# First-layer aggregation of a graph network: gathered rows scaled on ScalarE, one-hots of 64 columns by one compare

## The chip, the cores and the metric

The kernel runs on one core of a Trainium2 chip. Its time is the device time of one launch in microseconds (us), with all data in the chip's main memory at the start and the result there at the end. Before the change it is 4425.1 us, the median of three runs (4424.49 to 4427.12). Five engines work side by side, each through its own instructions in order, and meet by semaphores: TensorE (matrix products, PE), VectorE (DVE), ScalarE (ACT), GpSimd (POOL) and SyncE (SP), which here issues loads.

## The reference

Two layers of a graph network with 6250 nodes of 256 numbers and 206250 directed edges, sorted by their target. The first layer is the one that the change touches:

```
h   = relu(layernorm(x))                                    # 6250 x 256
L0  = h @ W_self + segment_sum((h @ W_nb)[src] * w[:, None], dst) + bias
x   = x + L0
h   = relu(layernorm(x))
x   = x + L1(h, src, dst, edge_attr_4, edge_attr_16)         # radial network, gather, products, segment_sum
```

Since the product with W_nb is linear, the kernel sums rows of h per target first and multiplies by W_nb afterwards. The radial network of L1 (16 numbers an edge to 64, 64, 64, each with silu) does not depend on nodes; the kernel computes it while the first layer runs.

## The kernel before, in words

**Tiling.** The edges are cut into 202 units of 1024 (`NU`), each of two halves `j` of 4 groups (`G`) of 128 edges. A group's 128 edges lie on the 128 partitions. Units alternate between two sets of buffers, `s` = 0 and 1.

**A unit of the first layer.** GpSimd gathers rows of h by source index, one indirect transfer for each group (L462), into `rows_g`, part of the tile `work`. VectorE subtracts the unit's first target from the targets (`rel`, L485) and makes eight one-hots (L500): column c of group q holds the edge's weight where `rel` equals c, else 0. As the edges are sorted, a unit's targets lie in a window of `WU` = 128 consecutive nodes. TensorE multiplies (function `sums`, L632): the gathered rows, 128 edges by 128 of the 256 features, are the loaded (stationary) operand, the one-hot is streamed through, and the 16 products of a unit add up in one PSUM bank, features on partitions and window nodes on columns. Each fp32 product is two passes in the profile. VectorE adds the window to the accumulator `acc` (L582).

**The radial network beside it.** For the same unit TensorE computes z1 (L657), z2 (L664) and z3 (L670) and ScalarE the silu of each: r1 (L697), r2 (L700), r3 (L705). ScalarE also starts the store of r3 to main memory (`r_tab`, L690). A transpose on TensorE (L621) and a copy on VectorE (L598) bring in the edge attributes.

**Self product.** The first 49 rounds of two units (`tile_part`) also carry x and h tiles in and compute h @ W_self + bias on TensorE (L643 to L649).

**What sets the order.** Each engine's program is written out by hand and goes through a loop over rounds. TensorE's order within a unit is z1, sums of half 0, transpose for the next unit, z2, self product (if any), sums of half 1, z3. ScalarE's is r1, r2, store, r3. `S["got"][s][j]` counts landed gathers, `S["hot"][s]` one-hots, `S["summed"][s][j]` sums of a half; GpSimd may overwrite a buffer when the sums that read it are counted. SyncE (`load_units`, L420 on) loads indices when the gathers of two units earlier have landed, and targets (L427), weights (L427) and edge attributes (L430) when their last user is done.

**Second layer.** Gathers of another table (also L462), scalings on ScalarE (L941), products on VectorE, products of a diagonal operand (L956) and sums (L969 to L972) on TensorE with windows of `W` = 32 nodes. It is not changed.

If one unit's targets don't fit into the window, the kernel repeats the layer's whole loop with shifted windows; with these edges (33 a node on average, so some 31 nodes a unit) it is passed once.

Of the kernel before, what the change touches and what calls it, by code (L numbers as in the profile page):

```python
# [8 lines left out]
ALU = mybir.AluOpType  # L9
# [17 lines left out]
ETAIL = E - (NU - 1) * 2 * SC  # L27
ROUNDS = NU // 2
SROWS = NSC // 4
WU = 128  # L30
W = 32

T = 50
# [22 lines left out]
def build(nc, x, src, dst, attr16, attr4, weight, w_self, w_nb, bias, w_up0, w_up1, m1, m2, m3, m4,  # L56
# [41 lines left out]
    with ExitStack() as ctx:  # L98
# [3 lines left out]
        def sem(name):  # L102
            return ctx.enter_context(nc.semaphore(name))
# [274 lines left out]
        x1s = work[:, 7168:8704].rearrange("p (j v g c) -> p j v g c", j=2, v=3, g=G)  # L378
        y = work[:, 8704:8960].rearrange("p (g c) -> p g c", g=G)
        onehot = mlp[:, :].rearrange("p (s k a w) -> p s k a w", s=2, k=8, a=5)  # L380
        hot_u = work[:, 8192:10240].rearrange("p (s k w) -> p s k w", s=2, k=8)
        rel = work[:, 10496:10504]
        idx = work[:, 10504:10520].bitcast(I32).rearrange("p (s k) -> p s k", s=2)
        dsti = work[:, 10520:10536].bitcast(I32).rearrange("p (s k) -> p s k", s=2)
# [93 lines left out]
        def hot_steps(dve, S, u, use, s, layer):  # L478

            def step_rel():  # L480
                dve.wait_ge(S["edge"][s], use * 32 + 32)
                if layer == 0:
                    dve.wait_ge(S["hot"][1 - s], use + s)
                base = (bc(base_f[:, ds(u * 2, 1)], 2, G).to_broadcast([P, 2, G]), bc(base_f[:, ds(u * 2, 2)], 2, G))[layer]
                nc.vector.tensor_tensor(rel.rearrange("p (j g) -> p j g", j=2), dsti[:, s, :].rearrange("p (j g) -> p j g", j=2),  # L485
                                        base, ALU.subtract).then_inc(S["rel"], 1)

            def step_eq(gu):
                if layer == 0:
                    return  # L490
                dve.wait_ge(S["rel"], gu + 1)
                dve.wait_ge(S["summed"][s][1], use)
                nc.vector.tensor_tensor(onehot[:, s, :, 4, :], bc(win[:, 0:W], 1, 8), bc(rel, 2, W), ALU.is_equal).then_inc(S["eq"], 1)

            def step_hot(gu):
                if layer == 0:
                    dve.wait_ge(S["rel"], gu + 1)
                    dve.wait_ge(S["summed"][s][1], use)
                    for q in range(8):
                        last = nc.vector.tensor_scalar(hot_u[:, s, q, :], win_ps, rel[:, q:q + 1], wgt[:, s, q:q + 1],  # L500
                                                       ALU.is_equal, ALU.mult)
                    last.then_inc(S["hot"][s], 1)
                else:
                    dve.wait_ge(S["eq"], gu + 1)
                    for j in range(2):
                        v = sh[:, s, 16 * j:16 * j + 16].rearrange("p (k a) -> p k a", a=4)
                        last = nc.vector.tensor_tensor(onehot[:, s, 4 * j:4 * j + 4, 0:4, :], bc(onehot[:, s, 4 * j:4 * j + 4, 4, :], 2, 4),  # L507
                                                       bc(v, 3, W), ALU.mult)
                    last.then_inc(S["hot"][s], 1)

            return step_rel, step_eq, step_hot
# [21 lines left out]
        def row_of(tab, u):  # L533

            return tab[ds(u, 1), :, :].rearrange("o p n -> (o p) n")

        tile_in = sem("tile_in")
        tile_tp = sem("tile_tp")
        tile_ht = sem("tile_ht")
# [4 lines left out]
        with nc.Block() as block:  # L544
            @block.sync
            def _(sp):
                def load_tile(k, pz):

                    sp.wait_ge(tile_x1, pz * NT + k)
                    if isinstance(k, int):  # L550
                        sp.dma_start(xt_in[0:LAST, :], x[k * P:N, :]).then_inc(tile_in, 16)
                    else:
                        sp.dma_start(xt_in, x[ds(k * P, P), :]).then_inc(tile_in, 16)
                    sp.dma_start(ht_in, h_tab[ds(k * P, P), :]).then_inc(tile_in, 16)

                load_units(sp, 0, S, ((dsti, dst_u), (wgt, w_u)), 
                           lambda u, s: [(attr[:, s, :].rearrange("p (j n) -> p j n", j=2), unit_of(a16_u, u))], [S["hot"]], load_tile)

            @block.gpsimd
            def _(pool):  # L560
# [54 lines left out]
            @block.tensor  # L615
            def _(pe):
                def turn(s, use, gu):

                    pe.wait_ge(S["rad"][s], use * 16 + 16)
                    pe.wait_ge(at_ready, gu)  # L620
                    nc.tensor.transpose(ps[:, 0, 0:P], attr[:, s, :], ident[:, :]).then_inc(S["rad_used"][s], 1)  # L621

                def sums(s, j, k, use):

                    pe.wait_ge(S["got"][s][j], k * (16 * G) + 16 * G)
                    if j == 0:
                        pe.wait_ge(S["hot"][s], use + 1)
                        pe.wait_ge(S["added"][s], use)
                    for g in range(G):
                        q = j * G + g  # L630
                        for half in range(2):
                            mm = nc.tensor.matmul(ps[:, 6 + s, half * WU:(half + 1) * WU], rows_g[:, s, q, half * P:(half + 1) * P],  # L632
                                                  hot_u[:, s, q, :], start=(q == 0 and half == 0), stop=(q == 7 and half == 1))
                    mm.then_inc(S["summed"][s][j], 1)

                def tile_part(k, s):

                    done = pz * NT + k
                    if s == 0:
                        pe.wait_ge(tile_in, done * 32 + 32)  # L640
                        pe.wait_ge(tile_x1, done)
                        for b in range(2):
                            mm = nc.tensor.transpose(ps[:, 4, b * P:(b + 1) * P], ht_in[:, b * P:(b + 1) * P], ident[:, :])  # L643
                        mm.then_inc(tile_tp, 1)
                    else:
                        pe.wait_ge(tile_ht, done + 1)
                        nc.tensor.matmul(ps[:, 4, D:2 * D], ones[0:1, :], bias_sb[:, :], start=True, stop=False)
                        for b in range(2):
                            mm = nc.tensor.matmul(ps[:, 4, D:2 * D], hT[:, b * P:(b + 1) * P], ws_sb[:, b, :], start=False, stop=(b == 1))  # L649
                        mm.then_inc(tile_self, 1)  # L650

                def unit(k, s, last=False, tile=False):
                    use, gu = pz * ROUNDS + k, pz * NU + k * 2 + s
                    pe.wait_ge(at_ready, gu + 1)
                    pe.wait_ge(r1_ready, gu)
                    for q in range(4):
                        mm = nc.tensor.matmul(ps[:, 1, q * P:(q + 1) * P], m1_sb[:, q, :], attr_t, start=True, stop=True)  # L657
                    mm.then_inc(z1_ready, 1)
                    sums(s, 0, k, use)
                    if not last:  # L660
                        turn(1 - s, use + s, gu + 1)
                    pe.wait_ge(r1_ready, gu + 1)
                    pe.wait_ge(r2_ready, gu)
                    nc.tensor.matmul(ps[:, 2, :], m2_sb[:, :], r1, start=True, stop=True).then_inc(z2_ready, 1)  # L664
                    if tile:
                        tile_part(k, s)
                    sums(s, 1, k, use)
                    pe.wait_ge(r2_ready, gu + 1)
                    pe.wait_ge(r3_ready, gu)
                    nc.tensor.matmul(ps[:, 3, :], m3_sb[:, :], r2, start=True, stop=True).then_inc(z3_ready, 1)  # L670

                with pe.Fori(0, passes(pe, 0)) as pz:
                    pe.wait_ge(S["fresh"], pz)
                    turn(0, pz * ROUNDS, pz * NU)
                    with pe.Fori(0, NT) as k:
                        for s in range(2):
                            unit(k, s, tile=True)
                    with pe.Fori(NT, ROUNDS - 1) as k:
                        for s in range(2):
                            unit(k, s)  # L680
                    for s in range(2):
                        unit(ROUNDS - 1, s, last=(s == 1))
                    pe.sem_inc(S["settled"], 1)

            @block.scalar
            def _(act):
# [3 lines left out]
                    act.dma_start(row_of(r_tab, u), r3[:, s]).then_inc(r3_stored[s], 16)  # L690

                with act.Fori(0, passes(act, 0)) as pz:
                    def unit(k, s, first=False):
                        use, gu = pz * ROUNDS + k, pz * NU + k * 2 + s
                        act.wait_ge(z1_ready, gu + 1)
                        act.wait_ge(z2_ready, gu)
                        nc.scalar.activation(r1, ps[:, 1, :], ACT.Silu).then_inc(r1_ready, 1)  # L697
# [2 lines left out]
                        nc.scalar.activation(r2, ps[:, 2, :], ACT.Silu).then_inc(r2_ready, 1)  # L700
                        if not first:
                            store(k * 2 + s - 1, 1 - s, gu - 1)
                        act.wait_ge(r3_stored[s], use * 16)
                        act.wait_ge(z3_ready, gu + 1)
                        nc.scalar.activation(r3[:, s, :], ps[:, 3, :], ACT.Silu).then_inc(r3_ready, 1)  # L705
# [676 lines left out]
```

## Time and profile before

| | |
|---|---|
| median of three runs | 4425.1 us |
| profiled execution, its own time | 4433.25 us |
| its span (first to last instruction) | 4431.5 us |
| TensorE, VectorE, ScalarE, GpSimd busy | 81%, 59%, 39%, 71% of the span |
| mean granted TensorE clock | 0.975 of full speed |

The span is divided between the two layers: up to about 2090 us the first, from about 2190 us on the second, with a stage of dense products between them. Shares over the whole span therefore mix stages with different limits, and what the first layer is worth is read from its own stretch. The granted clock has two levels in this profile, 1.00 (2.4 GHz) and 0.50 (1.2 GHz); a mean between them over a stretch is a mixture.

### The profile page before, as it was taken

The numbers are of one execution on the slowest core, as the hardware profiler recorded it, in microseconds if no ns is written. First come the engines' busy times: TensorE is split into PE (matmuls) and PEld (weight loads), VectorE is DVE, ScalarE is ACT, GpSimd is POOL, SyncE is SP. The second block draws the span as 40 slices with busy tenths as digits, with TensorE's granted clock in tenths as the row PEclk, the third lists the DMA queues.
The fourth block names the chain that finished last, engine by engine and source line by source line (L and its number), as shares of the span: only waits on it lengthen the run. The fifth ranks groups of instructions, "written<-read, shape, count | busy, mean of one in ns | idle before, by whom it ended". The sixth has DMA issues, their size and how long they took to land. (4 is left out here: it accounts for less than half of the span.)

```text
span 4431.5 us, 82646 instructions
## 1 busy us (share of the span) xinstructions
PE 3599.8 (81%) x21904; PEld 2706.3 (61%) x21904; DVE 2611.9 (59%) x6836; ACT 1707.6 (39%) x5748; POOL 3153.5 (71%) x3289
## 2 busy tenths in 40 slices
PE   3777777777677777677899999999999999999974
PEld 2555555555555555555666666666666666666654
DVE  4333333333333333333688888888888888888866
ACT  3111111111111111111655555555555555555532
POOL 6777777777777777776377777777777777777712
PEclk9999999999999999999999999999999999999997
DMA  6555555555555555554544444444444444444423
GB/s 203 151 153 150 153 150 153 151 153 144 138 139 138 138 139 138 139 138 123 202 132 133 133 131 133 133 133 133 133 133 133 133 133 132 133 133 133 133 81 117
DMA packets 662021, 617.92 MB, mean 139 GB/s; under 512 B 447802, under 2 KB 505591, under 8 KB 661256
## 3 DMA queue, kind: packets, MB, share of 16 engines
q0 software_dynamic: 156208, 424.62, 34.0%
q1 hardware_dynamic: 475980, 139.93, 13.4%
q10 hardware_dynamic: 29808, 53.06, 3.1%
q8 instruction: 12, 0.20, 0.0%
q14 instruction: 13, 0.11, 0.0%
HBM read 531.61 MB, written 85.70 MB: 139 GB/s over the span
## 5 line engine op out<-in xcount | busy, mean ns | idle before, releaser
L462 POOL DMA_INDIRECT work<-h_tab,work x1616 | 1531.8, 948 | 520.2 <-issue 491.5
L462 POOL DMA_INDIRECT work<-up_tab,work x1616 | 1542.9, 955 | 496.6 <-issue 458.0
L941 ACT ACTIVATE work<-work 128x64 f32<-128x64 f32 x4848 | 1201.3, 334 | 849.9 <-DMA work<-up_tab,work 849.9
L632 PE MATMUL ps<-work 128*128 128x128 f32 x6464 | 856.7, 288 | 521.1 <-DMA work<-h_tab,work 521.1
L632 PEld LDWEIGHTS ps<-work 128*128 128x128 f32 x6464 | 782.5, 198 | 669.8 <-DMA work<-h_tab,work 559.9
L969 PE MATMUL ps<-mlp,work 128*128 128x128 f32 x3232 | 763.1, 318 | 152.4 <-DVE work L1013 142.4
L956 PE MATMUL ps<-m_diag,work 128*128 128x512 f32 x1616 | 806.6, 622 | 9.4 <-DMA work<-r_tab 9.4
L969 PEld LDWEIGHTS ps<-mlp,work 128*128 128x128 f32 x3232 | 492.7, 192 | 480.3 <-issue 295.0
L582 DVE TENSOR_TENSOR acc<-acc,ps 128x256 f32 x202 | 85.2, 422 | 975.5 <-PE ps L632 975.5
L972 PE MATMUL ps<-mlp,work 128*128 128x32 f32 x3232 | 628.7, 277 | 0.0
L500 DVE TENSOR_SCALAR work<-ps,work 128x128 f32<-128x128 f32 x1616 | 533.4, 402 | 12.4 <-DVE work L485 0.4
L971 PE MATMUL ps<-mlp,work 128*128 128x32 f32 x3232 | 497.1, 236 | 0.0
L972 PEld LDWEIGHTS ps<-mlp,work 128*128 128x128 f32 x3232 | 492.9, 193 | 0.0
L971 PEld LDWEIGHTS ps<-mlp,work 128*128 128x128 f32 x3232 | 492.7, 193 | 0.0
L705 ACT ACTIVATE work<-ps 128x512 f32<-128x512 f32 x202 | 120.6, 597 | 919.5 <-PE ps L670 919.5
L956 PEld LDWEIGHTS ps<-m_diag,work 128*128 128x128 f32 x1616 | 280.9, 194 | 208.6 <-issue 199.1
L700 ACT ACTIVATE mlp<-ps 128x512 f32<-128x512 f32 x202 | 120.6, 597 | 698.6 <-PE ps L664 698.6
L1011 DVE TENSOR_TENSOR work<-ps,work 128x768 f32<-128x768 f32 x404 | 383.6, 950 | 0.0
L1004 DVE TENSOR_TENSOR work<-work 128x256 f32<-128x256 f32 x404 | 171.9, 426 | 306.2 <-ACT work L941 300.3
L657 PEld LDWEIGHTS ps<-mlp,m_sb 128*128 128x128 f32 x1616 | 215.6, 194 | 105.0 <-issue 102.9
L1008 DVE TENSOR_TENSOR work<-ps,work 128x512 f32<-128x512 f32 x404 | 276.0, 683 | 1.0 <-PE ps L956 1.0
L507 DVE TENSOR_TENSOR mlp<-mlp,work 128x512 f32<-128x512 f32 x404 | 259.7, 683 | 0.0
(183 smaller groups left out, 2848.9 us busy)
## 6 DMA issues: line engine op xcount, KB each, us to landing
r_tab<-work ACTq DMA_DIRECT2D x202, 256.0 KB, 2.4
work<-r_tab SPq DMA_DIRECT2D x202, 256.0 KB, 3.1
work<-h_tab,work POOLq DMA_INDIRECT x1616, 2.7
work<-up_tab,work POOLq DMA_INDIRECT x1616
mlp<-in_edge_attr SPq DMA_DIRECT2D x201, 64.0 KB
work<-in_src SPq DMA_DIRECT2D x402, 4.0 KB, 1.7
work<-in_dst SPq DMA_DIRECT2D x402, 4.0 KB
h_tab<-work SPq DMA_DIRECT2D x10, 640.0 KB, 6.7
```

Source lines behind the costliest of these rows:

```text
L462: pool.indirect_dma_start(out=rows_g[:, s, q, :], out_offset=None, in_=table, in_offset=bass.IndirectOffsetOnAxis(ap=idx[:, s, q:q + 1], a ...
L500: last = nc.vector.tensor_scalar(hot_u[:, s, q, :], win_ps, rel[:, q:q + 1], wgt[:, s, q:q + 1], ALU.is_equal, ALU.mult)
L507: last = nc.vector.tensor_tensor(onehot[:, s, 4 * j:4 * j + 4, 0:4, :], bc(onehot[:, s, 4 * j:4 * j + 4, 4, :], 2, 4), bc(v, 3, W), ALU.mult)
L632: mm = nc.tensor.matmul(ps[:, 6 + s, half * WU:(half + 1) * WU], rows_g[:, s, q, half * P:(half + 1) * P], hot_u[:, s, q, :], start=(q == ...
L657: mm = nc.tensor.matmul(ps[:, 1, q * P:(q + 1) * P], m1_sb[:, q, :], attr_t, start=True, stop=True)
L941: last = nc.scalar.activation(x1s[:, j, v, g, :], rows_g[:, s, q, (v + 1) * C:(v + 2) * C], ACT.Copy, scale=sh[:, s, a:a + 1])
L956: mm = nc.tensor.matmul(ps[:, 2 * j + two, :], r3[:, s, (2 * j + two) * P:(2 * j + two + 1) * P], m4_diag[:, :, :].rearrange("p h d -> p ( ...
L969: nc.tensor.matmul(bank[:, 0:4 * W], pair[:, 2, :], hot[:, 1:5, :].rearrange("p a w -> p (a w)"), start=(g == 0), stop=False)
L971: nc.tensor.matmul(bank[:, 4 * W:5 * W], pair[:, 0, :], hot[:, 0, :], start=False, stop=False)
L972: mm = nc.tensor.matmul(bank[:, 5 * W:6 * W], pair[:, 1, :], hot[:, 0, :], start=False, stop=(g == G - 1))
L1008: nc.vector.tensor_tensor(to[:, :, 0:6:5, :], t[:, :, 0:2, :], bc(up[:, :, 0, :], 2, 2), ALU.mult)
L1011: nc.vector.tensor_tensor(to[:, :, 1:4, :], bc(t[:, :, 3, :], 2, 3), up[:, :, 1:4, :], ALU.mult)
```

## The change

The weight leaves the one-hot and goes to the rows. ScalarE multiplies each gathered group (128 edges by 256 features, in place) by its edges' weights, with four activations for a half (`weigh`), and counts the half in a new semaphore `weighed`; TensorE's sums wait for that count in place of the landing. The one-hot then holds only 0 and 1, so VectorE makes all eight of a unit with one compare. The window becomes 64 nodes wide in place of 128, and with it each one-hot, the PSUM window and the add into `acc`. SyncE loads new targets and weights only when the sums of the unit that used them are done.

```diff
-WU = 128
+WU = 64
...
-                    for q in range(8):
-                        last = nc.vector.tensor_scalar(hot_u[:, s, q, :], win_ps, rel[:, q:q + 1], wgt[:, s, q:q + 1],
-                                                       ALU.is_equal, ALU.mult)
-                    last.then_inc(S["hot"][s], 1)
+                    nc.vector.tensor_tensor(hot_u[:, s], bc(win_ps, 1, 8), bc(rel, 2, WU), ALU.is_equal).then_inc(S["hot"][s], 1)
...
-                           lambda u, s: [(attr[:, s, :].rearrange("p (j n) -> p j n", j=2), unit_of(a16_u, u))], [S["hot"]], load_tile)
+                           lambda u, s: [(attr[:, s, :].rearrange("p (j n) -> p j n", j=2), unit_of(a16_u, u))], [S["hot"], [S["summed"][s][1] for s in range(2)]], load_tile)
...
-                    pe.wait_ge(S["got"][s][j], k * (16 * G) + 16 * G)
+                    pe.wait_ge(weighed, use * 4 + (2 * s + j + 1))
...
+                    def weigh(k, s, j, use):
+
+                        if j == 0:
+                            act.wait_ge(S["edge"][s], use * 32 + 32)
+                        act.wait_ge(S["got"][s][j], k * (16 * G) + 16 * G)
+                        for g in range(G):
+                            q = j * G + g
+                            last = nc.scalar.activation(rows_g[:, s, q, :], rows_g[:, s, q, :], ACT.Copy, scale=wgt[:, s, q:q + 1])
+                        last.then_inc(weighed, 1)
+
                     def unit(k, s, first=False):
                         use, gu = pz * ROUNDS + k, pz * NU + k * 2 + s
+                        weigh(k, s, 0, use)
                         act.wait_ge(z1_ready, gu + 1)
...
                         if not first:
                             store(k * 2 + s - 1, 1 - s, gu - 1)
+                        weigh(k, s, 1, use)
                         act.wait_ge(r3_stored[s], use * 16)
```

ScalarE, one unit of the loop over rounds, before (L697, L700, L705 are r1, r2, r3):

```order
L697 ACTIVATE mlp<-ps 128x512 [waits z2_ready,z1_ready]
L700 ACTIVATE mlp<-ps 128x512 [waits z3_ready,z2_ready]
L690 ISA [waits r3_ready]
L690 DMA r_tab<-work 128x512
L703 ISA
L705 ACTIVATE work<-ps 128x512 [waits z3_ready,r3_stored0]
```

The same unit of ScalarE after the change, where L700 is the scaling and L708, L711, L717 are r1, r2, r3:

```order
L697 ISA [waits edge1_0]
L700 ACTIVATE work<-work 128x256 [waits got1_00]
L700 ACTIVATE work<-work 128x256 x3
L706 ISA
L708 ACTIVATE mlp<-ps 128x512 [waits z2_ready,z1_ready]
L711 ACTIVATE mlp<-ps 128x512 [waits z3_ready,z2_ready]
L688 ISA [waits r3_ready]
L688 DMA r_tab<-work 128x512
L700 ACTIVATE work<-work 128x256 [waits got1_01]
L700 ACTIVATE work<-work 128x256 x3
L715 REGISTER_ALU
L717 ACTIVATE work<-ps 128x512 [waits z3_ready,r3_stored0]
```

Four scalings now stand ahead of r1, and four between r2 and r3; both groups wait for landed gathers.

TensorE, the first unit of a round, before (L657, L664, L670 are z1, z2, z3, L632 the sums, L643 the transposes of the self product):

```order
L657 MATMUL ps<-mlp,m_sb 128x128 x3
L625 ISA
L627 ISA [waits got1_00]
L632 MATMUL ps<-work 128x128 [waits added1_0,hot1_0]
L632 MATMUL ps<-work 128x128 x7
L619 ISA
L621 MATMUL ps<-ident,mlp 128x128 [waits at_ready,rad1_1]
L664 MATMUL ps<-mlp,m_sb 128x512 [waits r2_ready,r1_ready]
L640 ISA
L643 MATMUL ps<-ident,work 128x128 [waits tile_x1,tile_in]
L643 MATMUL ps<-ident,work 128x128
L632 MATMUL ps<-work 128x128 [waits got1_01]
```

And after (L655, L662, L668 are z1, z2, z3, L630 the sums):

```order
L655 MATMUL ps<-mlp,m_sb 128x128 x3
L623 ISA
L625 REGISTER_ALU [waits weighed]
L630 MATMUL ps<-work 128x64 [waits added1_0,hot1_0]
L630 MATMUL ps<-work 128x64 x7
L617 ISA
L619 MATMUL ps<-ident,mlp 128x128 [waits at_ready,rad1_1]
L662 MATMUL ps<-mlp,m_sb 128x512 [waits r2_ready,r1_ready]
L638 ISA
L641 MATMUL ps<-ident,work 128x128 [waits tile_x1,tile_in]
L641 MATMUL ps<-ident,work 128x128
L630 MATMUL ps<-work 128x64 [waits weighed]
```

The order on TensorE is the same; both groups of sums wait for ScalarE's count where they waited for the landing, and stream 64 columns.

## Rows read from the trace of the kernel before

**Rows 1.** Costliest groups: line, engine, count | busy us, mean ns | idle before, releaser.

```profile
L462 POOL DMA_INDIRECT work<-h_tab,work x1616 | 1531.8, 948 | 520.2 <-issue 491.5
L941 ACT ACTIVATE work<-work 128x64 f32<-128x64 f32 x4848 | 1201.3, 334 | 849.9 <-DMA work<-up_tab,work 849.9
...
L500 DVE TENSOR_SCALAR work<-ps,work 128x128 f32<-128x128 f32 x1616 | 533.4, 402 | 12.4 <-DVE work L485 0.4
...
L705 ACT ACTIVATE work<-ps 128x512 f32<-128x512 f32 x202 | 120.6, 597 | 919.5 <-PE ps L670 919.5
```

**Rows 2.** Waits, 400 to 1900 us: total us, times, longest us.

```profile
PE ps L632 <- DMA work<-h_tab,work: 388.6, 278, 2.4
POOL work L462 <- issue: 365.6, 1199, 0.3
```

**Rows 3.** Timeline of one first-layer unit: start us, us, engine, line.

```profile
1349.06 2.02 PE L632 MATMUL ps<-work 128*128 128x128 f32 x16 [1.30 <-DMA work<-h_tab,work]
...
1352.09 0.60 ACT L700 ACTIVATE mlp<-ps 128x512 f32<-128x512 f32 x1 [3.69 <-PE ps L664]
...
1353.95 1.86 PEld L632 LDWEIGHTS ps<-work 128*128 128x128 f32 x16 [2.73 <-DMA work<-h_tab,work]
1353.95 2.05 PE L632 MATMUL ps<-work 128*128 128x128 f32 x16 [1.90 <-DMA work<-h_tab,work]
...
1355.15 0.41 SPq L427 DMA_DIRECT2D work<-in_edge_weight  x1
...
1355.75 0.37 SPq L430 DMA_DIRECT2D mlp<-in_edge_attr  x1
1355.84 1.02 PE L670 MATMUL ps<-mlp,m_sb 128*128 128x512 f32 x2
...
1356.96 0.60 ACT L705 ACTIVATE work<-ps 128x512 f32<-128x512 f32 x1 [4.28 <-PE ps L670]
1357.21 0.17 DVE L485 TENSOR_TENSOR work<-work,base_f 128x8 f32<-128x8 int32 x1 [0.65 <-DMA work<-in_edge_weight]
```

**Rows 4.** Timeline, second layer: narrow passes, scalings, and L956 at full clock.

```profile
3000.22 1.96 PE L956 MATMUL ps<-m_diag,work 128*128 128x512 f32 x4
...
3001.97 2.97 ACT L941 ACTIVATE work<-work 128x64 f32<-128x64 f32 x12 [1.94 <-DMA work<-up_tab,work]
...
3002.96 0.30 PEld L971 LDWEIGHTS ps<-mlp,work 128*128 128x128 f32 x2
...
3003.19 0.30 PEld L972 LDWEIGHTS ps<-mlp,work 128*128 128x128 f32 x2
```

**Rows 5.** Groups by shape: a ScalarE activation of 384 columns.

```profile
L1246 ACT ACTIVATE work<-ps 128x384 f32<-128x384 f32 x25 | 12.3, 491 | 29.6 <-PE ps L1205 29.6
```

**Rows 6.** Timeline of ScalarE, first layernorm: activations of 128x256 with scale and bias.

```profile
39.89 2.55 ACT L287 ACTIVATE work<-acc,nbias,rstd  x5
```

**Rows 7.** Timeline between the layers: TensorE released by ScalarE.

```profile
2146.80 1.08 ACT L895 ACTIVATE work<-ps 128x512 f32<-128x512 f32 x2 [2.42 <-PE ps L801]
...
2147.45 1.16 PE L810 MATMUL ps<-up_sb,work 128*128 128x128 f32 x8 [0.33 <-ACT work L895]
```

**Rows 8.** Windows: us, busy us of each engine, granted clock (PEclk), DMA share, GB/s.

```profile
core 0: us, PE busy (x) PEld busy (x) DVE busy (x) ACT busy (x) POOL busy (x), PEclk, DMA share, GB/s
1050.00:2050.00 1000.00, 712.26 (x4482) 561.87 (x4481) 349.44 (x1092) 177.95 (x298) 756.63 (x799) 0.96 0.51 139
...
1070.00:1080.00 10.00, 8.05 (x46) 6.75 (x45) 2.90 (x10) 1.79 (x3) 7.56 (x9) 0.83 0.50 139
...
1280.00:1290.00 10.00, 7.67 (x42) 5.81 (x42) 3.46 (x13) 1.61 (x3) 7.56 (x9) 0.83 0.52 139
```

**Rows 9.** Timeline of a unit in which the clock falls.

```profile
1402.14 0.60 ACT L700 ACTIVATE mlp<-ps 128x512 f32<-128x512 f32 x1 [3.70 <-PE ps L664]
...
1404.20 3.45 PE L632 MATMUL ps<-work 128*128 128x128 f32 x16 [2.10 <-DMA work<-h_tab,work]
...
1408.85 0.60 ACT L705 ACTIVATE work<-ps 128x512 f32<-128x512 f32 x1 [6.11 <-PE ps L670]
```

**Rows 10.** Timeline of TensorE in the second layer, behind narrow passes.

```profile
2613.06 3.58 PE L956 MATMUL ps<-m_diag,work 128*128 128x512 f32 x4
```

More of the change, by code:

```diff
@@ L380, in build @@
         onehot = mlp[:, :].rearrange("p (s k a w) -> p s k a w", s=2, k=8, a=5)
-        hot_u = work[:, 8192:10240].rearrange("p (s k w) -> p s k w", s=2, k=8)
+        hot_u = work[:, 8192:9216].rearrange("p (s k w) -> p s k w", s=2, k=8)
         rel = work[:, 10496:10504]
@@ L535, in row_of @@
             return tab[ds(u, 1), :, :].rearrange("o p n -> (o p) n")
+        weighed = sem("weighed")
         tile_in = sem("tile_in")
@@ L692, in _ @@
                 with act.Fori(0, passes(act, 0)) as pz:
+                    act.wait_ge(S["fresh"], pz)
+                    def weigh(k, s, j, use):
[6 more added lines that the diff above has]
+                        last.then_inc(weighed, 1)
                     def unit(k, s, first=False):
                         use, gu = pz * ROUNDS + k, pz * NU + k * 2 + s
+                        weigh(k, s, 0, use)
                         act.wait_ge(z1_ready, gu + 1)
```

## The prediction

> **What bounds the kernel now.** I read the costliest groups first, because the change lies in the first layer alone and the groups show which engine is full there. GpSimd's gather of the first layer has 1616 instructions, eight for each of 202 units of 1024 edges. Its busy time and the idle time put down to its own issuing are 1531.8 + 491.5 = 2023.3 us [rows 1], so one unit takes 2023.3 / 202 = 10.02 us. Next come the waits of a long stretch of that layer. Over 1199 gathers GpSimd lost 365.6 us to issuing, 0.3 us at the most before any one, and waited for no other engine [rows 2]. TensorE waited 388.6 us for gathered rows [rows 2], and ScalarE for TensorE (919.5 us before r3 alone [rows 1]). So the first layer goes at the rate at which GpSimd issues gathers; everyone else has slack inside 10.02 us. What the change does to the time is decided by whether the rest of the loop still fits into it.
>
> For that I read one unit in the timeline [rows 3]. The first four gathered tiles go through TensorE from 1349.06 (16 passes, L632), the second layer of the small network follows on TensorE, and ScalarE's r2 starts at 1352.09: 3.03 us. The other four tiles start at 1353.95, then z3, and ScalarE's r3 starts at 1356.96: 3.01 us. The sums wait only for the landing of rows, and none of ScalarE's three activations is followed at once by sums that need it.
>
> **What the change takes away.** Eight compares of 128 columns leave VectorE and one of 512 columns comes (533.4 us over the layer before [rows 1]), and the add of a window into the accumulator is halved. Neither of the waits of [rows 2] is one for VectorE, so this is worth 0. The sums keep their 32 passes a unit: the gathered rows are the loaded operand, and there are as many of them. Only the columns streamed through each pass fall from 128 to 64. What a pass with fewer columns costs is shown by the second layer, where pairs of loads for 128x32 passes start at 3002.96 and 3003.19, 0.115 us a pass [rows 4], while the 16 weight loads of a first-layer sum take 1.86 us, 0.116 each [rows 3]. I take 0 for the narrower passes.
>
> **What it adds, and where.** ScalarE gets eight activations of 128x256 a unit, in two groups of four, and TensorE's sums wait for the group in place of the landing. A 128x64 copy with the same kind of scale takes 334 ns [rows 1], and 12 of them take 2.97 us [rows 4]: (2.97 - 0.334) / 11 = 0.240 us apart, so neighbours overlap by 0.094. Columns cost (597 - 491) / 128 = 0.83 ns each, from 128x512 [rows 1] against 128x384 [rows 5]. A 128x256 copy is then 334 + 192 x 0.83 = 493 ns, and four take 3 x 0.399 + 0.493 = 1.69 us. Bounds: four of the 128x64 copies, 3 x 0.240 + 0.334 = 1.05 us; four of the 128x256 activations that also have a bias, 4/5 of 2.55 = 2.04 us [rows 6]. I take 1.69, since both its ingredients are ScalarE rows.
>
> The place matters more than the 1.69. ScalarE works in order: scale, r1, r2, scale, r3, and then the next unit's scale. TensorE works in order: z1, sums, z2, sums, z3. The second group stands behind r2, which needs z2, which stands behind the first sums; the next unit's first group stands behind r3, which needs z3, which stands behind the second sums. So every step of a unit now waits for the one before, and the loop closes from unit to unit. Its length: sums to r2 3.03, sums to r3 3.01, and twice the way from an activation's start to the next sums. That way is r2 or r3 (0.597 [rows 1]) less the overlap 0.094, plus 1.69, plus ScalarE's end to TensorE's start. The last is seen where a pair of activations starts at 2146.80 and takes 1.08 us, so (1.08 + 0.094) / 2 = 0.587 each, and TensorE, released by the first, starts at 2147.45 [rows 7]: 0.06 us. Together 2 x (0.503 + 1.69 + 0.06) + 6.04 = 10.55 us, against GpSimd's 10.02. GpSimd then waits, and the unit grows by 0.53 us: 202 x 0.53 = 107 us. r1 runs beside the sums, the r_tab store beside r2.
>
> **The clock.** In the second part of the layer the granted clock is below full in 7 of the 30 stretches of 10 us from 1060 to 1360, the first and the last of which are in [rows 8], about one unit in 4.3. In such a unit TensorE stood still for 2.10 us before the second sums, the clock went down to 1.2 GHz, and the sums from 1404.20 took 3.45 us; r3 came at 1408.85, 4.65 us after their start where 3.01 is usual, so 1.64 us late [rows 9]. Today GpSimd's slack swallows that. In the closed loop it counts in full. From z2's end to the second sums TensorE will now stand still for 0.04 + 0.503 + 1.69 + 0.06 = 2.29 us in each unit (0.04 is r2's start at 1402.14 less z2's end, 1404.20 - 2.10), longer than before that fall. What it does in between becomes narrower passes, and those stand ahead of a fall in the second layer too: behind a run of 128x128 and 128x32 passes the four passes of L956 take 3.58 us [rows 10] where they take 1.96 elsewhere [rows 4]. In the first 98 units a transpose or the self product fills part of the gap. Bounds: no fall, 0; one fall in each unit, 202 x 1.64 = 331 us. I take four falls in five of the last 104 units and two in five of the first 98: (83 + 39) x 1.64 = 200 us. This is my choice between the bounds; the middle of them would be 166.
>
> **Loads.** SyncE's load of the next targets and weights now waits for the unit's last sums, and the edge attributes and the tiles of the self product are queued behind it. From a weight load's issue to its first use are 1357.21 - 1355.15 = 2.06 us, and the attributes go out 0.60 us after the weights [rows 3]. If the targets are issued at the sums' end, the weights half a microsecond later, the attributes land some 3.2 us after that end. TensorE needs them behind the next unit's first sums: z3 1.02, then 0.1 + 0.503 + 1.69 + 0.06, then 1.9 of passes, 5.3 us after it. So 2 us of cover hide this at 0; uncovered it would be at most 3.2 us a unit, far outside what I expect.
>
> **Sum.** 107 + 200 = 307 us on the profiled execution's 4433.25 us: 4740. The median of the runs, 4425.1, lies 8.2 us lower, so 4732 us.
>
> **Rivals.** *The loop stays above GpSimd's pace, but the clock falls no oftener than now.* For it: the gaps grow by 0.2 us alone. 202 x 0.23 = 47 falls x 1.64 = 77, so 4425 + 107 + 77 = 4609, and 4532 with no fall at all. *The clock falls in each unit.* For it: the same gap comes in every unit. 4425 + 107 + 331 = 4863. *The narrower passes are shorter, and the loop fits under the gathers.* If a pass of 64 columns takes half, each sum loses 16 x 0.058 = 0.93 us, the loop is 8.69 us, GpSimd sets 10.02 as before, and the time is 4425, not slower. It decides from 0.53 / 32 = 0.017 us a pass on, that is at passes of 0.099 us or less. Against it are the 128x32 passes of [rows 4] at 0.115. The same end is reached if four scalings take 1.42 us or less. The Trainium skill, "TensorE: Matmul & The Clock Gate", section "Step-by-step: what each phase is for", says at its FILL phase that a stream of matmuls goes at its number of moving columns; by that rule this rival would be the forecast. The rows of the second layer disagree with it for these operands, which are loaded anew for each pass. *The gathers get faster without the eight compares on VectorE.* Against it: in the stretch of [rows 2] no gather was held longer than 0.3 us, with compares beside some and not beside others, so nothing is there to be given back; it would need the gathers themselves to shorten, and even then the loop of 10.55 us would be the bound. [...] *The change does nothing to the layer's order* is excluded, as the waits on ScalarE's count show.
>
> **How the numbers follow.** The forecast, a closed loop with falls in some 120 of the 202 units, gets 0.55; clock as now 0.20; a fall in each unit or a longer scaling 0.18; the loop under the gathers 0.05; faster gathers 0.02. What this kernel's measurement can tell from no change is about 0.2%, 9 us. Slower then has 0.55 + 0.20 + 0.18 = 0.93, no change 0.05, faster 0.02. The range leaves out the last two and the outer parts of the second and third: 4550 to 4865; the likeliest case alone has 4640 to 4820.
>
> **What would show it.** Right: GpSimd's gathers show a wait for TensorE's sums; ScalarE's four scalings take about 1.7 us; TensorE's sums wait for ScalarE; a unit without a fall is about 10.55 us long; the granted clock of the layer is under the 0.96 of its second part now [rows 8]; the second layer is as long as before. Wrong: a unit of 10.0 us with GpSimd still waiting for its own issue alone, or sums of 16 passes clearly shorter than 1.9 us at full clock.

## The result, and the profile after

The changed kernel takes 5248.1 us (median; 5238.1 to 5265.3) against 4425.6 us before: the ratio is 1.186, with a 95% interval of 1.183 to 1.189. It is 822.5 us slower. The forecast was slower, 4732 us, with 4865 us as the upper end of the range; the direction was right and the size was far too small.

The second layer did not change. The first layer did, and the profile says where. From the costliest groups of the changed kernel (line, engine, count, busy us and mean ns, then idle time before them and what released it):

```profile
L462 POOL DMA_INDIRECT work<-h_tab,work x1616 | 1526.9, 945 | 1324.3 <-issue 738.0
L462 POOL DMA_INDIRECT work<-up_tab,work x1616 | 1542.2, 954 | 496.2 <-issue 443.3
L630 PE MATMUL ps<-work 128*128 128x64 f32 x6464 | 1173.0, 358 | 585.7 <-ACT work L700 585.7
...
L700 ACT ACTIVATE work<-work 128x256 f32<-128x256 f32 x1616 | 687.0, 496 | 0.9 <-issue 0.2
```

The gathers themselves take as long as in [rows 1], 945 ns against 948, but GpSimd now stands idle for 1324 us in the first layer in place of 520; in the second (the row of up_tab) nothing moved. The 738.0 put down to issuing also hold gaps of up to 3.5 us whose releaser the trace doesn't name, where [rows 2] has 0.3 at most. TensorE's sums wait for ScalarE's scaling, 585.7 us. The scaling is 687.0 us for 404 groups of four, 1.70 us a group. Of the waits between 400 and 2700 us, two rows show that the roles are exchanged; in [rows 2] GpSimd had waited for nobody:

```profile
PE ps L630 <- ACT work L700: 477.1, 308, 2.3
POOL work L462 <- PE ps L630: 433.2, 163, 3.7
```

And the granted clock. The windows of the changed kernel (us; busy us of each engine; PEclk is the third number from the end), first the whole first layer, then ten-microsecond pieces:

```profile
90.00:2880.00 2790.00, 2219.71 (x9312) 1674.16 (x9312) 317.64 (x892) 981.29 (x2180) 1501.88 (x1590) 0.65 0.37 103
...
1590.00:1600.00 10.00, 8.55 (x33) 7.25 (x33) 1.14 (x3) 3.24 (x8) 5.24 (x6) 0.50 0.34 88
1600.00:1610.00 10.00, 7.67 (x30) 6.10 (x30) 0.29 (x1) 2.24 (x5) 3.78 (x4) 0.50 0.29 92
```

With 1.00 and 0.50 as the only levels, a mean of 0.65 says that TensorE was at 1.2 GHz for 70% of the layer. In the kernel before the second part of the layer had 0.96 [rows 8]. A unit that lies wholly at the low level, in the timeline of the changed kernel (start us, us, engine and line; L668 is z3, L711 r2, L717 r3, L700 the scaling, L630 the sums):

```profile
1593.98 2.02 PE L668 MATMUL ps<-mlp,m_sb 128*128 128x512 f32 x2
...
1596.10 0.60 ACT L717 ACTIVATE work<-ps 128x512 f32<-128x512 f32 x1 [5.64 <-PE ps L668]
1596.70 1.70 ACT L700 ACTIVATE work<-work 128x256 f32<-128x256 f32 x4
...
1598.65 3.65 PE L630 MATMUL ps<-work 128*128 128x64 f32 x16 [0.94 <-ACT work L700]
...
1604.25 0.60 ACT L711 ACTIVATE mlp<-ps 128x512 f32<-128x512 f32 x1 [5.37 <-PE ps L662]
...
1604.79 1.70 ACT L700 ACTIVATE work<-work 128x256 f32<-128x256 f32 x4
...
1606.54 3.67 PE L630 MATMUL ps<-work 128*128 128x64 f32 x16 [2.33 <-ACT work L700]
1609.91 0.55 PEld L668 LDWEIGHTS ps<-mlp,m_sb 128*128 128x128 f32 x2
1610.01 2.02 PE L668 MATMUL ps<-mlp,m_sb 128*128 128x512 f32 x2
...
1612.13 0.60 ACT L717 ACTIVATE work<-ps 128x512 f32<-128x512 f32 x1 [5.64 <-PE ps L668]
```

The reader can go round the loop here, each step released by the one before: r3 at 1596.10, scaling, sums at 1598.65 (2.55 us), r2 at 1604.25 (5.60), scaling, sums at 1606.54 (2.29), r3 at 1612.13 (5.59). Together 16.03 us, against 10.55 forecast for a unit at full clock. ScalarE's two ways, forecast at 2.25 us each, are little longer; TensorE's two ways are 5.6 us where [rows 3] has 3.03 and 3.01.

Not every unit is like this one. From the start of one r3 to the next, the 201 units of the trace take 14.07 us on average. None has the full clock from end to end. 51 lie wholly at 1.2 GHz and take 16.0 us; the other 150 have both levels and take 13.4 us.

### The profile page after: what moved, and what is told of

It is laid out like the page before. It is cut to its first block and busy times, and to the rows that moved or that the text cites. A ratio compares the mean times of both kernels' runs of the same rounds, so it can differ in the third digit from the quotient of the medians.

```text
span 5247.0 us, 83659 instructions
## 1 busy us (share of the span) xinstructions
PE 4351.8 (83%) x21904; PEld 3237.1 (62%) x21904; DVE 2190.1 (42%) x5422; ACT 2347.3 (45%) x7365; POOL 3147.4 (60%) x3289
## 5 line engine op out<-in xcount | busy, mean ns | idle before, releaser
L462 POOL DMA_INDIRECT work<-h_tab,work x1616 | 1526.9, 945 | 1324.3 <-issue 738.0
L630 PE MATMUL ps<-work 128*128 128x64 f32 x6464 | 1173.0, 358 | 585.7 <-ACT work L700 585.7
L630 PEld LDWEIGHTS ps<-work 128*128 128x128 f32 x6464 | 1113.5, 267 | 812.9 <-ACT work L700 645.0
L700 ACT ACTIVATE work<-work 128x256 f32<-128x256 f32 x1616 | 687.0, 496 | 0.9 <-issue 0.2
L580 DVE TENSOR_TENSOR acc<-acc,ps 128x128 f32 x202 | 58.3, 289 | 1388.8 <-PE ps L630 1388.8
L717 ACT ACTIVATE work<-ps 128x512 f32<-128x512 f32 x202 | 120.6, 597 | 1032.6 <-PE ps L668 1032.6
L711 ACT ACTIVATE mlp<-ps 128x512 f32<-128x512 f32 x202 | 120.6, 597 | 806.4 <-PE ps L662 806.4
L655 PEld LDWEIGHTS ps<-mlp,m_sb 128*128 128x128 f32 x1616 | 332.1, 284 | 193.6 <-issue 192.9
L668 PE MATMUL ps<-mlp,m_sb 128*128 128x512 f32 x404 | 382.8, 1048 | 0.0
L596 DVE COPY mlp<-ps 128x128 f32<-128x128 f32 x202 | 58.9, 291 | 722.8 <-PE ps L619 722.8
L662 PE MATMUL ps<-mlp,m_sb 128*128 128x512 f32 x404 | 340.2, 941 | 0.0
```

Source lines behind the costliest of these rows:

```text
L462: pool.indirect_dma_start(out=rows_g[:, s, q, :], out_offset=None, in_=table, in_offset=bass.IndirectOffsetOnAxis(ap=idx[:, s, q:q + 1], a ...
L700: last = nc.scalar.activation(rows_g[:, s, q, :], rows_g[:, s, q, :], ACT.Copy, scale=wgt[:, s, q:q + 1])
```

## The experiments

**Theory A**: the scaling closes TensorE and ScalarE into a loop of 10.55 us a unit, longer than GpSimd's 10.02; the rest of the loss is the clock, which falls and stays low because narrow passes and TensorE's rests come together, and which a closed loop pays in full. **Theory B**: the rests alone hold the clock down. Two further rivals: the scaling costs as work on ScalarE, wherever it stands; or the loop is simply longer than worked out.

**1. Wide windows, all else as changed.**

```diff
-WU = 64
+WU = 128
...
-        hot_u = work[:, 8192:9216]
+        hot_u = work[:, 8192:10240]
```

> The changed kernel with windows and one-hots of 128 columns again; the scaling on ScalarE, its place, the single compare and SyncE's new wait stay. Theory A (the closed loop costs about 0.55 us a unit at full clock, and the rest comes from a clock that falls and stays low because the narrow passes join the rests): the granted clock of the first layer comes back to 0.95 or more, a unit takes 10.6 to 10.9 us, 4540 to 4620 us. Theory B (TensorE's rests for ScalarE alone hold the clock down, whatever the width of the passes): the clock stays at 0.6 to 0.7 and the time near 5250 us.

Measured: 4651.7 us, ratio 1.051 (1.049 to 1.053). The window of its first layer:

```profile
90.00:2290.00 2200.00, 1526.13 (x9294) 1177.21 (x9294) 449.25 (x889) 978.48 (x2175) 1497.68 (x1586) 0.96 0.48 131
```

The clock is back at 0.96 with the same waits for ScalarE, so theory B falls: TensorE's rest between z2 and the second sums is 2.32 us on average in this run and in the changed kernel (units without the self product). 596 us of the 822 hang on the width of the passes, although a narrow pass is no longer than a wide one at full clock. The time is 32 us over the upper end that I had given. The trace of this run divides the remaining 227 us. From r3 to r3, units at the full clock throughout take 10.58 us inside a round of two units and 10.88 us from one round to the next, so 10.73 on average: 202 x (10.73 - 10.02) = 143 us for the loop. In 79 of the 201 units the clock falls, and these take 11.78 us: 79 x 1.05 = 83 us for the falls that are left, which the kernel before hides under GpSimd's slack.

**2. Narrow windows in the kernel before, nothing scaled on ScalarE.**

```diff
-WU = 128
+WU = 64
...
-        hot_u = work[:, 8192:10240]
+        hot_u = work[:, 8192:9216]
```

> The kernel before with windows and one-hots of 64 columns as the only change: the eight weighted compares stay on VectorE and nothing is scaled on ScalarE. Theory A: the clock of the first layer falls clearly under that of before (0.96 in the second part), to 0.75 to 0.9, but the loop is open and GpSimd's 10.02 us a unit cover most of it: 4425 to 4480 us. Theory B: the rests are those of before, so the clock is as before and the time is 4425 us. If narrow passes were dear in themselves at full clock, the sums of 16 passes would take more than 1.9 us.

Measured: 4425.4 us, ratio 1.000 (0.999 to 1.001). The window of the first layer in the kernel before, then the same window of this one, and this one's wait of GpSimd between 400 and 1900 us:

```profile
90.00:2060.00 1970.00, 1463.35 (x9228) 1138.46 (x9228) 724.07 (x2258) 352.28 (x590) 1490.64 (x1573) 0.98 0.53 145
```

```profile
90.00:2060.00 1970.00, 1644.18 (x9251) 1269.47 (x9249) 594.50 (x2264) 353.13 (x592) 1489.74 (x1577) 0.86 0.54 145
```

```profile
POOL work L462 <- issue: 357.3, 1173, 0.3
```

The narrow passes alone take the clock from 0.98 to 0.86. It costs nothing, as GpSimd still waits for nobody: an open loop has room for a slower TensorE. Narrow windows also gain nothing.

**3. Idle matmuls in TensorE's rests.** The changed kernel, with matmuls of constants whose result is overwritten unread.

```diff
+                def keep(n, to):
+
+                    for _ in range(n):
+                        nc.tensor.matmul(to, m2_sb[:, :], ws_sb[:, :, :].rearrange("p k n -> p (k n)")[:, 0:3 * P],
+                                         start=True, stop=True)
...
                     if tile:
                         tile_part(k, s)
+                    if not (tile and s == 1):
+                        pe.wait_ge(r3_ready, gu)
+                        keep(3, ps[:, 3, 0:3 * P])
                     sums(s, 1, k, use)
...
                     nc.tensor.matmul(ps[:, 3, :], m3_sb[:, :], r2, start=True, stop=True).then_inc(z3_ready, 1)
+                    keep(1, ps[:, 2, 0:3 * P])
```

> The changed kernel, with matmuls of constants that nobody reads put into TensorE's two rests of a unit: three of 128x384 after z2 (not where the self product stands) and one after z3. Theory A: the clock stays at full speed, a unit takes the closed loop's 10.55 us, and the time falls to 4530 to 4590 us although TensorE does more. If the clock is not what costs (the loop is simply longer than I worked out), the time stays at 5250 us or rises by the extra work.

Measured: 4594.9 us, ratio 1.038 (1.037 to 1.040). More work on TensorE, and 653 us less than the changed kernel; it is 5 us over the upper end that I had given. The window of its first layer, and one unit in the timeline (L637 are the idle matmuls, L721 r2, L677 z3, L727 r3, L710 the scaling):

```profile
90.00:2230.00 2140.00, 1881.76 (x10560) 1365.65 (x10561) 316.15 (x886) 976.56 (x2169) 1494.30 (x1582) 0.98 0.49 134
```

```profile
1700.64 1.97 PE L630 MATMUL ps<-work 128*128 128x64 f32 x16 [1.11 <-ACT work L710]
...
1703.42 2.10 PE L637 MATMUL ps<-ws_sb,m_sb 128*128 128x384 f32 x6
...
1703.62 0.60 ACT L721 ACTIVATE mlp<-ps 128x512 f32<-128x512 f32 x1 [2.74 <-PE ps L668]
...
1704.15 1.70 ACT L710 ACTIVATE work<-work 128x256 f32<-128x256 f32 x4
1705.91 1.86 PEld L630 LDWEIGHTS ps<-work 128*128 128x128 f32 x16 [1.00 <-ACT work L710]
1705.91 2.00 PE L630 MATMUL ps<-work 128*128 128x64 f32 x16 [0.39 <-ACT work L710]
...
1708.92 0.60 ACT L727 ACTIVATE work<-ps 128x512 f32<-128x512 f32 x1 [3.06 <-PE ps L677]
...
1711.16 2.00 PE L630 MATMUL ps<-work 128*128 128x64 f32 x16 [0.80 <-ACT work L710]
```

From sums to r2 2.98 us, to the second sums 2.29, to r3 3.01, to the next unit's sums 2.24: 10.52 us, the closed loop at full clock, where 10.55 was forecast. That is a step inside a round; from one round to the next a unit at full clock takes 10.83 us in this trace, so the average is 10.68. The loop is thus 0.13 us longer than worked out, 26 us over the layer, and that rival falls. The 16 loads of narrow passes take 1.86 us as in [rows 3].

**4. The same with only the rest after z2 filled** (the last added line of experiment 3 left out).

> As the run with idle matmuls in both of TensorE's rests, but with those after z3 left out: only the rest between z2 and the second sums is filled. Theory A: the clock is between that of the changed kernel (0.65 in the layer) and that of both rests filled (0.98), and the time between 4600 and 4850 us. If the rest after z2 alone made the clock fall, the time would be that of both filled, 4595 us.

Measured: 4683.8 us, ratio 1.056 (1.055 to 1.058), the clock of the first layer in between:

```profile
90.00:2330.00 2240.00, 1868.72 (x10201) 1370.68 (x10201) 316.94 (x889) 981.08 (x2180) 1501.00 (x1589) 0.93 0.47 129
```

Filling the rest after z2 alone gives back 564 of the 653 us, and filling the one after z3 as well 89 more (83, if each run is taken from the kernel before in its own set of runs). The rest after z3 was not filled by itself, so these are not the shares of the two rests in the loss.

**5. The scaling one place earlier.** Four activations for the second half stand ahead of r2 and those for the next unit's first half ahead of r3; the columns stay at 64. The very first scaling goes ahead of the loop over rounds, and the last round is taken out of it.

```diff
                     def unit(k, s, first=False, last=False):
-                        weigh(k, s, 0, use)
...
                         nc.scalar.activation(r1, ps[:, 1, :], ACT.Silu).then_inc(r1_ready, 1)
+                        weigh(k, s, 1, use)
...
                         nc.scalar.activation(r2, ps[:, 2, :], ACT.Silu).then_inc(r2_ready, 1)
                         if not first:
                             store(k * 2 + s - 1, 1 - s, gu - 1)
-                        weigh(k, s, 1, use)
+                        if not last:
+                            weigh(k + s, 1 - s, 0, use + s)
...
```

> The changed kernel with ScalarE's scalings one place earlier: those of the second half ahead of r2, those of the next unit's first half ahead of r3; columns stay at 64. Theory A: the loop is open again, GpSimd's gathers set 10.02 us a unit while the clock lets TensorE keep up: 4425 to 4520 us, with the clock still under that of before. If ScalarE's 3.4 us of scaling a unit were the cost wherever they stand, or narrow passes alone, the time would stay above 5000 us.

Measured: 4427.9 us, ratio 1.0005 (0.9995 to 1.0015). The window of the first layer, and two waits between 400 and 1900 us:

```profile
90.00:2060.00 1970.00, 1663.27 (x9258) 1286.30 (x9258) 315.76 (x885) 973.49 (x2168) 1489.86 (x1577) 0.86 0.53 145
```

```profile
ACT work L700 <- DMA work<-h_tab,work: 686.4, 293, 3.6
...
POOL work L462 <- issue: 347.0, 1139, 0.3
```

The same instructions in another order give back 820 us. ScalarE now waits for landings and no gather waits longer than 0.3 us. The clock is at 0.86, as in experiment 2. The scaling as work costs nothing here.

**6. The scaling one place earlier, and wide windows** (the edits of experiments 1 and 5 together).

> ScalarE's scalings one place earlier, as in the run that opened the loop, and windows of 128 columns. Theory A: an open loop and wide passes, so the time of the kernel before, 4425 us within 10 us, at its clock of 0.96 or more in the first layer; with the three runs that have one of the two or neither it shows that place and width act together. If the scaling itself held the clock down, it would be under 0.9 here too.

Measured: 4433.0 us, ratio 1.0005 (0.9996 to 1.0015), with 0.98 in the window of the first layer:

```profile
90.00:2060.00 1970.00, 1463.60 (x9242) 1136.90 (x9241) 444.75 (x883) 956.37 (x2164) 1489.93 (x1576) 0.98 0.52 145
```

So the scaling does not lower the clock, and place and width act together: closed and narrow 5248, closed and wide 4652, open and narrow 4428, open and wide 4433 us (beside 4425 to 4431 of the kernel before in the same sets of runs).

**7. Half of the scaling, wide windows** (with the edit of experiment 1). The loop is still closed, but short.

```diff
-                        for g in range(G):
+                        for g in range(G // 2):
```

> The changed kernel with windows of 128 columns, and only two of the four groups of a half scaled (two activations in place of four; the other rows go into the sums unweighted, so this part of the computation is left out). The scaling of a half then takes 0.9 us in place of 1.7, so the closed loop is 10.55 - 1.6 = 8.95 us at full clock. Theory A: that is under GpSimd's 10.02, so the time is that of the kernel before, 4425 us, within 10 us, and the clock is 0.95 or more: the loop's length against the gathers decides. If the wait of the sums for ScalarE costs by being there, whatever the loop's length, something of the 227 us of the run with four scalings and 128 columns stays: 4500 us or more.

Measured: 4432.1 us, ratio 1.0003 (0.9993 to 1.0013), with 0.99 in the window of the first layer:

```profile
90.00:2060.00 1970.00, 1457.26 (x9259) 1129.14 (x9258) 446.84 (x886) 684.60 (x1383) 1490.03 (x1576) 0.99 0.54 145
```

The loop was worked out at 8.95 us, and the shortest unit of the trace takes 8.99. Under GpSimd's 10.02 the wait for ScalarE costs nothing.

**8. Half of the scaling, narrow windows** (the same edit in the changed kernel).

> The changed kernel with its 64 columns, and only two of the four groups of a half scaled (the other rows go in unweighted, so this part of the computation is left out). At full clock the loop is 8.95 us and fits under GpSimd's 10.02; at 1.2 GHz it is about 14 us and doesn't. Theory A: the clock falls as often as with narrow passes in the open loop, and whether it comes back decides: a granted clock near 0.65 and 4600 to 5000 us if a low clock holds itself in the closed loop, or 0.85 and 4425 to 4480 us if the shorter rests let it come back. If only ScalarE's time counted, the result would be that of the run with 128 columns, 4425 us.

Measured: 4432.8 us, ratio 1.0005 (0.9996 to 1.0015). The window of the first layer:

```profile
90.00:2060.00 1970.00, 1619.22 (x9245) 1237.34 (x9243) 314.92 (x883) 669.13 (x1379) 1489.99 (x1577) 0.89 0.54 145
```

It is the second of the two ends that I had left open: the clock comes back often enough. It still falls in 137 of the 201 units, and three lie wholly at 1.2 GHz and take 14.3 us. But units at the full clock take as little as 8.94 us and make up for them, and between 400 and 1900 us no gather waits longer than 0.3 us. So narrow passes and sums that wait for ScalarE don't hold the clock down by themselves. One thing that differs is TensorE's rest between z2 (L662) and the second sums, here 1.51 us:

```profile
1706.51 1.02 PE L662 MATMUL ps<-mlp,m_sb 128*128 128x512 f32 x2
1709.05 2.00 PE L630 MATMUL ps<-work 128*128 128x64 f32 x16 [1.51 <-ACT work L700]
```

In the units without the self product it is 1.55 us on average, against 2.32 in the changed kernel (2.33 in its unit shown in the section on the result): shorter by the 0.8 us that two activations take.

## Why the prediction was wrong, point by point

- **What bounds the kernel before: right.** GpSimd's 10.02 us a unit; every open variant returns to it.
- **Narrow passes are worth 0: right at full clock** (1.86 us for 16 loads of either width), and so the rival in which they bring the loop under the gathers is out. By the rule of the Trainium skill, "TensorE: Matmul & The Clock Gate", section "Step-by-step: what each phase is for", FILL phase, the sums would have gone at half. The 1.86 us disagree with it for operands that are loaded anew for each pass.
- **The scaling takes 1.69 us: right**, 1.70 measured.
- **The closed loop is 10.55 us: right inside a round, a little short over two units.** Experiment 3 has 10.52, but 10.83 from one round to the next. I had taken the way from ScalarE's end to TensorE's start at 0.06 us for every unit; in the unit shown in the section on the result, the way from r3 to the sums of a new round is 2.55 us and that from r2 to the second sums 2.29. At 10.68 on average the loop's part of the loss is 202 x 0.66 = 133 us in place of 107.
- **The loads at 0: right for the path, but not fully told.** I had weighed the targets, weights and attributes, not the next unit's index load, which stands behind the new wait as well: GpSimd waited for an index load 16 times, 20.3 us in all, between 400 and 2700 us, which bounds what this can have cost there.
- **The gathers get faster: out**, 945 ns against 948.
- **The clock, 200 us as 122 falls of 1.64 us: this step failed.** Less the loop's 133 us, some 690 of the 822 us are left for it, 3.4 us for each of the 202 units. Both factors were too small. The count: none of the units is free of 1.2 GHz, also among the first 98, where I had taken two falls in five units. The price: 1.64 us was taken from a unit of the open loop [rows 9], where TensorE worked on without a rest after the fall and the clock was back before r3 came at 1408.85. Two windows of the kernel before show it at 0.50 and at 1.00 (third number from the end):

```profile
1407.75:1408.00 0.25, 0.25 (x1) 0.03 (x1) 0.21 (x1) 0.00 (x0) 0.25 (x1) 0.50 0.38 98
...
1408.25:1408.50 0.25, 0.25 (x2) 0.10 (x1) 0.00 (x0) 0.00 (x0) 0.22 (x1) 1.00 0.65 262
```

  In the closed loop TensorE goes on resting for ScalarE at the low clock as well, and the clock stays low for longer: against 10.68 us at full clock, the 51 units wholly at 1.2 GHz take 5.3 us more, and the 150 with both levels 2.7 us more. And "one fall in each unit" was put down as an upper bound, 331 us. It was none, for nothing in the rows excluded a unit that lies at 1.2 GHz altogether. The rows allowed another bound: TensorE's two ways, 3.03 and 3.01 us, take at most as much again at half the clock, an estimate of 202 x 6.04 = 1220 us. The 690 us lie a little above the middle between 0 and that. I had the narrow passes as a hint [rows 10] and gave them no term of their own; experiments 1 and 3 show that without them, or with the rests filled, 4652 and 4595 us would have come, inside the range.

What the runs don't settle is why the clock soon comes back in experiment 8 and mostly doesn't in the changed kernel: the rest after z2 differs, but so do the pace and the other rest.

## What to carry to other kernels

When a step moves from one engine to another, write down the order of both engines over one round of the loop and ask whether each now waits for the other: a loop closed between two engines has their summed times as its length, and that length beside the gathers' pace decided here whether anything was lost, while moving the same eight activations by one place cost nothing. A slower clock cost nothing here while another engine set the pace and some 690 us once the closed loop did, so the bound to put down for it is the whole round at 1.2 GHz, not the one fall seen in a trace with slack. Fewer columns behind a stationary operand that is loaded for each pass saved no time and took the clock from 0.98 to 0.86.

## What the runs showed of the hardware

That narrow passes at an unchanged rate lower the granted clock even where TensorE rests no more than before (experiment 2: 0.98 to 0.86 at equal time and equal order, with TensorE busy for 1644 us of the 1970 against 1463). That matmuls of no use, put into two rests of a unit, raised it from 0.65 to 0.98 and made the kernel 653 us faster. And that a TensorE that goes on resting at 1.2 GHz can stay there for a whole unit of 16 us (51 of 201 units of the changed kernel), where in the kernel before it was back at 2.4 GHz within the unit of [rows 9] and no unit lay at the low clock throughout.
